# Adding the attention mask on VectorE instead of TensorE, and the order of GpSimd's sums in the pipeline behind it

## The chip, the cores and the metric

One core of one Trainium2 chip. The metric is the device time of one execution in microseconds (us), the median of several runs. TensorE does the matrix products and the transposes, VectorE, ScalarE and GpSimd the element-wise work, and SyncE issues most of the DMAs. In the profile they are PE (PEld for its weight loads), DVE, ACT, POOL and SP.

## The reference

Four small graph networks follow each other on 64 graphs of 128 nodes with 256 features. After each the state goes through `x = layernorm(x + network(x))`.

```python
# first network, three layers l
si, sj = x @ attn_w[l, :d], x @ attn_w[l, d:]
scores = si[:, :, None] + sj[:, None, :] + attn_b[l]
scores = where(scores >= 0, scores, 0.2 * scores)
scores = where(mask, scores, -inf)            # mask: edge or diagonal
agg = softmax(scores) @ x
h = layernorm(x + agg) * g1 + beta1
x = layernorm(h + gelu(h @ W1 + b1) @ W2 + b2) * g2 + beta2
# second: attention as above, of each row only the 16 largest weights kept, then elu
# third: x + x @ (weights[0] + weights[1]).T + sums of rows of a bias table picked by the edge labels
# fourth: scores (h attn) h^T, masked softmax, elu(weights @ h)
```

## The kernel before

The graphs are taken in 16 batches of four (`G = 4`), so that a tile of scores is 128x512 (node by graph and node) and a tile of features 128x1024. Each engine has its own instruction list, written out by hand in the order in which it is to run, and semaphores tie the lists together. Long stretches are hardware loops over steps, each loop body one step (first network) or two (pipeline).

**First network** (`first_network`). There are 48 steps, step `t` being batch `t` mod 16 of layer `t` div 16. Step `t` works on three batches at once: the feed-forward part of `t`, the attention and first layernorm of `t + 1`, and the scores of `t + 2`. On TensorE a step is `up(t)` (the hidden layer, with weights and inputs split in two fp16 halves, so three products for one; among them `turn(t+1)`, transposes of the probabilities), `gather` (probabilities times features), `down` for four graphs; behind the second graph stands `spread(t+2)` and behind the third `heads(t+1)` (transposes of the normalised features for the next `up`). `spread` puts the column scores into rows of a PSUM bank by four transposes (L416), and a fifth product, identity times mask in bf16 (L418), adds the mask there: 0 for an edge and -9e15 for none.

VectorE's step ends with `scores(t+2)` (L569, reads the spread bank), `norm1_end(t+1)` (L616, the normalisation that `heads` waits for), `scores_end(t+2)` (L576, the leaky step on `v`; L579, the maximum), `head_low(t+1)` (L623, the lower fp16 half of what `heads` turned, for which `up(t+1)` waits) and `residual2(t, 0)`. ScalarE takes the exponentials after the maximum. GpSimd does the powers for the layernorms (L252) and the gains: `gain1` is a product (L257) and a sum (L260) of 128x1024, started by the end of `norm1_end`; `gain2` is the same after the second layernorm (L266, L269). In steps 1 to 12 GpSimd also builds masks of later batches.

**The pipeline** (`other_networks`). The second, third and fourth network run as front, middle and back of one pipeline: step `i` has batch `i + 2` in front, `i + 1` in the middle and `i` in the back. VectorE's order in a step: moments of the back's norm `n3`, `less_one` of the front's elu (L1328, on `r2`), 4 of 16 one-hot rows `hots` of the labels (L1274, bf16), the back's normalisation, 8 rows, `less_one` of the back, 4 rows, moments of `n2`, the front's scores, the middle's normalisation, the top-k (`largest`), and so on. The front's elu is the sum of a positive and a negative part: `r2 = u1 + posf + (negf - 1)`. GpSimd adds `u1 + posf` first (`front_sum`, L979) and VectorE then adds `negf - 1` into it. GpSimd's other work in a step: the powers of four norms (`root`, L946), `enter` (L961 and a cast, L965: a new batch comes in) and the sum of the back's elu (`back_sum`, L971). Two of GpSimd's waits in its `step` hold it back until VectorE has written all one-hot rows, and until the middle's normalisation is done.

Of the kernel before, what the change touches and what calls it, by code (L numbers as in the profile page):

```python
# [5 lines left out]
F32, F16, BF16, I32 = mybir.dt.float32, mybir.dt.float16, mybir.dt.bfloat16, mybir.dt.int32  # L6
# [3 lines left out]
G = 4  # L10
# [18 lines left out]
def first_network(nc, xs, xin, adji2, x2_in, adj2_in, ident, half, bank, x, adj, attn_w, attn_b, w1, b1_down, w2, b2, g1, beta1, g2, beta2, g1_down, beta1_down):  # L29
# [3 lines left out]
    with ctx:  # L33
        def sb(name, shape, dt=F32):
            return ctx.enter_context(nc.sbuf_tensor(name, shape, dt))
# [2 lines left out]
            return ctx.enter_context(nc.semaphore(name))  # L38

        mask = sb("mask", [128, NG, G, N], BF16)  # L40
        identb = sb("identb1", [128, 128], BF16)
        w1h = sb("w1h", [128, L, KD, H], F16)
        w1l = sb("w1l", [128, L, KD, H], F16)
        w2h = sb("w2h", [128, L, KH, D], F16)
# [185 lines left out]
        def _(eng):  # L230
# [3 lines left out]
            eng.affine_select(out=ident[:, :], in_=ident[:, :], compare_op=ALU.not_equal, fill=1.0,  # L234
                              base=0, pattern=[[-1, 128]], channel_multiplier=1).then_inc(const_ready, 1)
            eng.wait_ge(const_ready, 2)
            eng.tensor_copy(identb[:, :], ident[:, :]).then_inc(const_ready, 1)
            eng.memset(one[:, :], 1.0).then_inc(one_ready, 1)
            eng.tensor_scalar(off_diag[:, :], ident[:, :], 1.0, FAR, ALU.subtract, ALU.mult).then_inc(init_chain, 1)
            for tile, src in ((g1b, g1), (betab, beta1), (b2_in, b2), (g2b, g2), (beta2b, beta2)):  # L240
# [168 lines left out]

        @block.tensor  # L410
        def _(eng):
            def spread(s, slot):

                eng.wait_ge(cols_done, 2 * G * (s + 1))
                for g in range(G):
                    eng.matmul(sp[:, g * N:(g + 1) * N], sij[:, G + g:G + g + 1].to_broadcast([128, 128]),  # L416
                               ident[:, :], start=(g == 0), stop=False, is_transpose=True, skip_group_check=True)
                eng.matmul(sp[:, :], identb[:, :], mask[:, slot, :, :].rearrange("p g n -> p (g n)"),  # L418
                           start=False, stop=True, skip_group_check=True).then_inc(spread_ready, 1)

            def turn(s):

# [62 lines left out]
                                         start=(k == 0 and a == 0 and w is w2h), stop=(k == KH - 1 and a == 1))  # L485
                ins.then_inc(ff_ready, 1)

            eng.wait_ge(const_ready, 3)
            eng.wait_ge(mask_chain, 2)
            spread(0, 0)  # L490
            shift(0)
            turn(0)
            gather(0, 0, first=True)
            shift(1)
            heads(0)
            shift(2)
            eng.wait_ge(mask_chain, 2 * NG_FIRST)
            spread(1, 1)

            def step(t, l, first=False, more=2):  # L500
                up(t, l, first, more)
                for g in range(G):
                    down(t, l, g, first)
                    if g == 1 and more >= 2:
                        eng.wait_ge(hb_ready, t + 1)
                        spread(t + 2, (t + 2) & (NG - 1))
                    if g == G - 2 and more >= 1:
                        heads(t + 1)

# [10 lines left out]
        def _(eng):  # L520
# [50 lines left out]
                                         in1=sij[:, 0:G].unsqueeze(2).to_broadcast([128, G, N]),  # L571
                                         op0=ALU.add, op1=ALU.add).then_inc(score_chain, 1)

            def scores_end(s):
                eng.wait_ge(score_chain, 2 * s + 1)
                eng.scalar_tensor_tensor(out=v[:, :, :], in0=v[:, :, :], scalar=SLOPE, in1=v[:, :, :],  # L576
                                         op0=ALU.mult, op1=ALU.max).then_inc(score_chain, 1)
                eng.wait_ge(score_chain, 2 * s + 2)
                eng.tensor_reduce(nm[:, :], v[:, :, :], AX.X, ALU.max, negate=True).then_inc(scores_ready, 1)  # L579

            def recip(s):
# [71 lines left out]
            cols(0, 0, 0, first=True)  # L653
            first_mask(0)
            scores(0, 0)
            scores_end(0)
            eng.wait_ge(cut_in, 16 * 3)
            eng.tensor_scalar(g1c[:, :, :], g1c[:, :, :], WS, None, ALU.mult).then_inc(g1c_ready, 1)
            for g in range(1, NG_FIRST):
# [8 lines left out]
            shift(0)  # L668
            cols(1, 1, 0)
            scores(1, 0)  # L670
            scores_end(1)
            for l in range(1, L):
                shift(l)

            def step(t, first=False, more=2):
                if not first:
                    residual2(t - 1, 1)
                    norm2(t - 1)
                for m in range(KH):
                    gelu_low(t, m)  # L680
                    if COLS_FROM <= m < COLS_FROM + G and more >= 2:
                        cols(t + 2, (t + 2) & (NG - 1), layer(t + 2), [m - COLS_FROM])
                    if m == END2_AT and not first:
                        norm2_end(t - 1)
                    if m == KH - 2 and more >= 1:
                        recip(t + 1)
                if more >= 1:
                    gathered(t + 1, (t + 1) & (NG - 1))
                    norm1(t + 1)
                if more >= 2:  # L690
                    scores(t + 2, layer(t + 2))
                if more >= 1:
                    norm1_end(t + 1)
                if more >= 2:
                    scores_end(t + 2)
                if more >= 1:
                    head_low(t + 1)
                residual2(t, 0, first)
# [11 lines left out]
def wait(eng, sem, value):  # L710

    if not isinstance(value, int) or value > 0:
        eng.wait_ge(sem, value)


def other_networks(nc, xs, xin, adji, x_in, adj_in, ident, half, bank, x, adj, w1g, a1g, w2g, bias, w3, b3_down, attn3, out):
# [3 lines left out]
    with ctx:  # L720
# [164 lines left out]
        def there(s):  # L885
            return not isinstance(s, int) or 0 <= s < NG
# [44 lines left out]
        @block.gpsimd  # L931
        def _(eng):
            eng.memset(bias0, 0.0).then_inc(const_ready, 1)
            eng.memset(pick[:, :, :], 0.0).then_inc(pick_chain, 1)
            eng.tensor_copy(identb[:, :], ident[:, :]).then_inc(const_ready, 1)
            for a in range(3):
                eng.wait_ge(pick_chain, a + 1)
                eng.affine_select(out=pick[:, :, :], in_=pick[:, :, :], compare_op=ALU.not_equal, fill=1.0,
                                  base=4 * a, pattern=[[1, 4], [-1, 32]], channel_multiplier=0)\
                   .then_inc(pick_chain if a < 2 else const_ready, 1)  # L940

            def root(n, s, shift=False):
# [24 lines left out]
            def back_sum(s, total):  # L967
                if there(s):
                    eng.wait_ge(bsum, s + 1)
                    eng.wait_ge(bpos, s + 1)  # L970
                    eng.tensor_tensor(out=total[:, :, :], in0=total[:, :, :], in1=posb[:, :, :], op=ALU.add)\  # L971
                       .then_inc(y_raw, 1)

            def front_sum(s, base):

                if there(s):
                    eng.wait_ge(fpos, s + 1)
                    wait(eng, n2.done, s)
                    eng.tensor_tensor(out=r2[:, :, :], in0=base[:, :, :], in1=posf[:, :, :], op=ALU.add)\  # L979
                       .then_inc(fsum, 1)  # L980

            def step(i, own):
                root(n3, i)
                if there(i + 1):
                    eng.wait_ge(hot_ready, 4 * (i + 1) + 4)
                back_sum(i - 1, y[1 - own])
                root(n2, i + 1)
                if there(i + 1):
                    eng.wait_ge(n2.done, i + 2)
                enter(i + 3, 1 - own)  # L990
                root(n1, i + 3, shift=True)
                root(n4, i - 1, shift=True)
                front_sum(i + 2, u1[own])

            steps(eng, step)


        @block.scalar
        def _(eng):
# [54 lines left out]
            def step(i, own):  # L1054
# [18 lines left out]
                signs(i + 2, fp, fagg, rif, rif_less, fri, posf, fpos, fsum, negf, fneg, u2_raw)  # L1073
# [165 lines left out]
        def _(eng):  # L1239
# [118 lines left out]
            def step(i, own):  # L1358
# [1 line left out]
                if there(b):  # L1360
                    eng.wait_ge(r3_ready, 2 * b + 2)
                moments(b, n3, r3, n2.done)
                less_one(f - 1, negf, fexpn, r2, r2, u2_raw, [(fsum, f)])
                hots(m, 0)
                normed(b, n3, r3, u3[own], [(bsum, b - 1), (u3_turned, 2 * b - 2)])
                hots(m, 1)
# [105 lines left out]
```

## Time and profile before

| what | value |
|---|---|
| median of 3 runs | 1879.28 us (1874.56 to 1879.68) |
| the profiled execution | 1874.56 us, its span 1872.8 us |
| busy, share of the span | PE 91%, PEld 65%, DVE 81%, ACT 62%, POOL 43% |
| mean granted clock of TensorE | 0.963 of full speed |
| first network, pipeline | to about 1270 us, from there to the end |

The span goes from the first to the last instruction of the profiled execution. A busy share is an average over both stages, so each stage has to be read by itself. The granted clock has two levels, full speed (2.4 GHz) and half (1.2 GHz). A line number names the line of the kernel; a helper that is called for several tensors has one line for all.

### The profile page before, as it was taken

To read this page: it belongs to the slowest core of one execution; us is meant where nothing else is said; L and a number is where in the kernel's file an instruction comes from. 1 tells how busy PE (TensorE), PEld (TensorE's weight loads), DVE (VectorE), ACT (ScalarE), POOL (GpSimd) and SP (SyncE) were. 2 spreads that over 40 slices of the span, in tenths; PEclk is the share of its full clock that TensorE was granted. 3 is DMA by queue.
4 is the path that set the end of the run, shared out by engine and by line. 5 is a ranking of instruction groups with operands and counts; after the bars stand their busy time and mean duration, and the time that the engine had idled before them with its cause. 6 is when DMAs were issued, how large, how long until landed. Compare 5 with 4: busy or idle time off the path is not lost. (4 is left out here: it accounts for less than half of the span.)

```text
span 1872.8 us, 38776 instructions
## 1 busy us (share of the span) xinstructions
PE 1702.1 (91%) x10832; PEld 1216.0 (65%) x10832; DVE 1507.6 (81%) x4736; ACT 1156.3 (62%) x2410; POOL 810.9 (43%) x522
## 2 busy tenths in 40 slices
PE   3989999999999999999999999993799888988984
PEld 3666666667777777777777777762576665666752
DVE  4677778888888888888888888864789888888963
ACT  1566765666655556566666555642478766866864
POOL 1254565544444444444444444433244433443422
PEclk9899999999999999999999999995899989999997
DMA  9210100000000000000100000002011101110000
GB/s 296 67 34 17 34 23 11 6 0 0 0 0 0 0 0 0 0 0 0 34 0 0 0 0 0 0 1 69 17 35 40 46 28 40 46 39 29 12 23 34
DMA packets 49420, 45.93 MB, mean 25 GB/s; under 512 B 2400, under 2 KB 47760, under 8 KB 49360
## 3 DMA queue, kind: packets, MB, share of 16 engines
q1 hardware_dynamic: 48240, 42.52, 7.1%
q0 software_dynamic: 400, 1.97, 0.3%
q10 hardware_dynamic: 720, 0.81, 0.2%
q14 instruction: 43, 0.35, 0.1%
q8 instruction: 17, 0.28, 0.1%
HBM read 36.90 MB, written 8.39 MB: 24 GB/s over the span
## 5 line engine op out<-in xcount | busy, mean ns | idle before, releaser
L484 PE MATMUL bank<-w2h,gt 128*128 (+1 forms) x3072 | 528.2, 273 | 0.0
L468 PE MATMUL bank<-ht,w1h 128*128 128x512 f16 x1536 | 457.4, 379 | 1.0 <-DVE gt L628 1.0
L484 PE MATMUL bank<-w2l,gt 128*128 (+1 forms) x1536 | 419.7, 273 | 0.0
L628 DVE TENSOR_TENSOR gt<-bank,gt 128x512 f16<-128x512 f32 x384 | 262.5, 684 | 77.6 <-ACT gt L375 77.6
L484 PEld LDWEIGHTS bank<-w2h,gt 128*128 128x128 f16 x3072 | 301.4, 98 | 35.9 <-issue 0.2
L468 PE MATMUL bank<-ht,w1l 128*128 128x512 f16 x768 | 291.3, 379 | 0.0
L266 POOL TENSOR_TENSOR xs<-z,g2b 128x1024 f32 (+1 forms) x48 | 113.2, 2358 | 403.8 <-DVE z L649 403.8
L361 ACT ACTIVATE ht<-bank 128x512 f16<-128x512 f32 x96 | 52.4, 594 | 346.0 <-PE bank L454 346.0
L372 ACT ACTIVATE bank<-bank,b1c 128x512 f32<-128x512 f32 x384 | 253.6, 660 | 3.9 <-PE bank L468 3.3
L468 PEld LDWEIGHTS bank<-ht,w1h 128*128 (+1 forms) x1536 | 150.3, 98 | 162.5 <-issue 2.7
L375 ACT ACTIVATE gt<-bank 128x512 f16<-128x512 f32 x384 | 229.3, 597 | 12.2
L946 POOL TENSOR_TENSOR n_rstd<-n_ve,half 128x4 f32<-128x4 f32 x64 | 80.4, 1257 | 223.6 <-DVE n_ve L1255 188.3
L589 DVE BATCH_NORM_STATS2 st<-z 128x6 f32<-128x256 f32 x384 | 164.0, 427 | 6.6
L484 PEld LDWEIGHTS bank<-w2l,gt 128*128 128x128 f16 x1536 | 150.7, 98 | 27.8
L252 POOL TENSOR_TENSOR rstd<-ve,half 128x4 f32<-128x4 f32 x96 | 97.9, 1019 | 155.5 <-DVE ve L597 155.5
L560 DVE SCALAR_TENSOR_TENSOR junk<-xs,aw 128x256 f32 (+1 forms) x384 | 145.5, 417 | 21.8 <-SPq L203 21.8
L257 POOL TENSOR_TENSOR hb<-z,g1b 128x1024 f32 (+1 forms) x48 | 119.9, 2497 | 91.9 <-DVE z L616 81.8
L468 PEld LDWEIGHTS bank<-ht,w1l 128*128 (+1 forms) x768 | 75.2, 98 | 90.8 <-issue 0.3
L260 POOL TENSOR_TENSOR hb<-hb,betab (+1 forms) x48 | 113.6, 2366 | 7.2 <-POOL hb L257 6.4
L269 POOL TENSOR_TENSOR xs<-xs,beta2b (+1 forms) x48 | 112.9, 2353 | 7.3 <-POOL xs L266 6.5
L1247 DVE BATCH_NORM_STATS2 n_st<-r 128x6 f32<-128x256 f32 x192 | 81.7, 426 | 29.0 <-issue 17.2
L638 DVE SCALAR_TENSOR_TENSOR z<-bank,hb 128x512 f32<-128x512 f32 x96 | 65.9, 686 | 45.6 <-PE bank L484 41.9
(175 smaller groups left out, 3262.6 us busy)
## 6 DMA issues: line engine op xcount, KB each, us to landing
xs<-in_x SPq DMA_DIRECT2D x16, 512.0 KB, 4.2
xin<-in_x SPq DMA_DIRECT2D x16, 512.0 KB, 3.9
out<-y SPq DMA_DIRECT2D x16, 512.0 KB, 2.9
adji<-in_adj SPq DMA_DIRECT2D x28, 256.0 KB, 2.9
xin<-in_L_gnn_W SPq DMA_DIRECT2D x8, 512.0 KB, 3.6
gt<-in_L_gnn_W SPq DMA_DIRECT2D x2, 1024.0 KB, 17.0
z<-in_adj SPq DMA_DIRECT2D x4, 256.0 KB, 8.7
hb<-in_L_gnn_W SPq DMA_DIRECT2D x1, 1024.0 KB, 9.2
```

What stands on the lines that cost most here:

```text
L252: eng.tensor_tensor(out=rstd[:, :], in0=ve[:, :], in1=half[:, :], op=ALU.pow).then_inc(rstd_ready, 1)
L257: eng.tensor_tensor(out=hb[:, s & 1, :, :], in0=z[:, :, :], in1=wide(g1b, l), op=ALU.mult)\
L260: eng.tensor_tensor(out=hb[:, s & 1, :, :], in0=hb[:, s & 1, :, :], in1=wide(betab, l), op=ALU.add)\
L266: eng.tensor_tensor(out=xs[:, slot, :, :], in0=z2[:, :, :], in1=wide(g2b, l), op=ALU.mult)\
L269: eng.tensor_tensor(out=xs[:, slot, :, :], in0=xs[:, slot, :, :], in1=wide(beta2b, l), op=ALU.add)\
L372: eng.activation(ring[m][:, :], ring[m][:, :], ACT.Gelu, scale=1.0 / WS, bias=b1c[:, l, m:m + 1]).then_inc(gelu_done, 1)
L375: eng.activation(gt[:, 0, m, :], ring[m][:, :], ACT.Copy).then_inc(gh_done, 1)
L468: ins = eng.matmul(ring[m][:, :], w[:, l, k, m * 128:(m + 1) * 128], ht[:, a, k, :], start=(n == 0), stop=(n == 3 * KD - 1))
L484: ins = eng.matmul(pair(ff, g), gt[:, a, k, g * N:(g + 1) * N], w[:, l, k, :], start=(k == 0 and a == 0 and w is w2h), stop=(k == KH - 1 a ...
L560: ins = eng.scalar_tensor_tensor(out=junk[:, a, :], in0=xs[:, slot, g, :], scalar=1.0, in1=aw[:, l, a * D:(a + 1) * D], op0=ALU.mult, op1= ...
L589: eng.bn_stats(st[:, g, :], zt[:, g, :]).then_inc(chain, 1)
L628: eng.tensor_tensor(out=gt[:, 1, m, :], in0=ring[m][:, :], in1=gt[:, 0, m, :], op=ALU.subtract)\
```

## The change

In the first network, `spread` no longer adds the mask: it is four plain transposes, and the waits for the mask and for `hb_ready` go from TensorE's list, with the bf16 identity that the product needed. The mask is added on VectorE in `scores_end`, by a tensor_tensor of 128x512 (fp32 scores, bf16 mask, both in SBUF) between the leaky step and the maximum. Since the mask comes after the leaky step, it isn't scaled by the slope any more; the softmax of it is the same.

In the pipeline, the front's elu is added in the other order. VectorE's `less_one` makes `r2 = u1 + (negf - 1)`, and GpSimd's `add_pos` adds `posf` to `r2` afterwards. In GpSimd's step this sum stands second, behind `root(n3)`; then come `enter`, the back's sum and the other powers. The two waits for the one-hot rows and the middle's normalisation are gone. The semaphores `fsum` and `u2_raw` change places.

```diff
             def spread(s):
                 eng.wait_ge(cols_done, 2 * G * (s + 1))
                 for g in range(G):
-                    eng.matmul(sp[:, g * N:(g + 1) * N], sij[:, G + g:G + g + 1].to_broadcast([128, 128]),
-                               ident[:, :], start=(g == 0), stop=False, is_transpose=True, skip_group_check=True)
-                eng.matmul(sp[:, :], identb[:, :], mask[:, slot, :, :].rearrange("p g n -> p (g n)"),
-                           start=False, stop=True, skip_group_check=True).then_inc(spread_ready, 1)
+                    ins = eng.transpose(sp[:, g * N:(g + 1) * N], sij[:, G + g:G + g + 1].to_broadcast([128, 128]),
+                                        ident[:, :])
+                ins.then_inc(spread_ready, 1)
...
                     if g == 1 and more >= 2:
-                        eng.wait_ge(hb_ready, t + 1)
-                        spread(t + 2, (t + 2) & (NG - 1))
+                        spread(t + 2)
...
+            def scores_end(s, slot):
+                eng.wait_ge(score_chain, 3 * s + 1)
                 eng.scalar_tensor_tensor(out=v[:, :, :], in0=v[:, :, :], scalar=SLOPE, in1=v[:, :, :],
                                          op0=ALU.mult, op1=ALU.max).then_inc(score_chain, 1)
+                eng.wait_ge(score_chain, 3 * s + 2)
+                eng.tensor_tensor(out=v[:, :, :], in0=v[:, :, :], in1=mask[:, slot, :, :], op=ALU.add)\
+                   .then_inc(score_chain, 1)
+                eng.wait_ge(score_chain, 3 * s + 3)
                 eng.tensor_reduce(nm[:, :], v[:, :, :], AX.X, ALU.max, negate=True).then_inc(scores_ready, 1)
...
             def step(i, own):
                 root(n3, i)
-                if there(i + 1):
-                    eng.wait_ge(hot_ready, 4 * (i + 1) + 4)
-                back_sum(i - 1, y[1 - own])
+                add_pos(i + 1, r2, fsum, posf, fpos, u2_raw)
+                enter(i + 3, 1 - own)
+                add_pos(i - 1, y[1 - own], bsum, posb, bpos, y_raw)
                 root(n2, i + 1)
-                if there(i + 1):
-                    eng.wait_ge(n2.done, i + 2)
-                enter(i + 3, 1 - own)
                 root(n1, i + 3, shift=True)
                 root(n4, i - 1, shift=True)
-                front_sum(i + 2, u1[own])
...
-                less_one(f - 1, negf, fexpn, r2, r2, u2_raw, [(fsum, f)])
+                less_one(f - 1, negf, fexpn, u1[1 - own], r2, fsum, [(n2.done, f - 1)])
```

## Rows read from the trace of the kernel before

**Rows 1.** The page's slices, 46.8 us each: busy tenths, granted clock in tenths.
```profile
PE   3989999999999999999999999993799888988984
PEclk9899999999999999999999999995899989999997
```

**Rows 2.** Timeline of TensorE, one step: start us, us, engine, line, operation.
```profile
619.82 0.38 PE L418 MATMUL bank<-mask,identb 128*128 x1
620.04 0.27 PE L484 MATMUL bank<-w2h,gt 128*128 x1
...
622.66 1.04 PE L454 MATMUL bank<-ident,z 128*128 128x128 f32 x8
...
626.15 0.59 PE L468 MATMUL bank<-ht,w1h 128*128 128x512 f16 x2
```

**Rows 3.** Timeline of VectorE in the same step.
```profile
622.43 0.68 DVE L576 SCALAR_TENSOR_TENSOR v<-v 128x512 f32<-128x512 f32 x1
623.15 0.69 DVE L579 TENSOR_REDUCE nm<-v 128x4 f32<-128x512 f32 x1
623.93 1.29 DVE L623 TENSOR_TENSOR ht<-bank,ht 128x512 f16<-128x512 f32 x2
```

**Rows 4.** Timeline of VectorE, one step of the pipeline.
```profile
1606.76 1.38 DVE L1264 TENSOR_SCALAR u<-r,n_mv,n_rstd 128x256 f32<-128x256 f32 x4 [0.21 <-POOL n_rstd L946]
1608.06 1.70 DVE L1274 TENSOR_SCALAR hot<-labt 128x512 bf16<-128x512 bf16 x8
...
1611.62 0.88 DVE L1247 BATCH_NORM_STATS2 n_st<-r 128x6 f32<-128x256 f32 x2
```

**Rows 5.** Timeline of GpSimd in the step of the first network.
```profile
622.89 2.44 POOL L257 TENSOR_TENSOR hb<-z,g1b 128x1024 f32 x1 [1.79 <-DVE z L616]
625.50 2.36 POOL L260 TENSOR_TENSOR hb<-hb,betab  x1 [0.17 <-POOL hb L257]
```

**Rows 6.** Timeline of all engines at the pipeline's start.
```profile
1282.03 2.36 POOL L961 TENSOR_TENSOR r<-xin,xs 128x1024 f32<-128x1024 f32 x1 [2.19 <-ACT u L1050]
...
1282.36 2.58 DVE L1389 TENSOR_TENSOR wm<-y 128x512 f32<-128x512 f32 x1 [2.95 <-DMA hh<-in_L_gnn_bias]
```

**Rows 7.** Waits, 130 to 1200 us: us in total, times, longest.
```profile
PE bank L454 <- DVE z L616: 16.5, 11, 2.1
```

**Rows 8.** Stretches: us, busy per engine, then granted clock, DMA share, GB/s.
```profile
160.00:210.00 50.00, 45.83 (x293) 31.20 (x291) 38.55 (x115) 36.15 (x65) 24.77 (x14) 0.97 0.11 32
210.00:260.00 50.00, 45.82 (x307) 32.05 (x305) 37.29 (x113) 33.43 (x60) 28.35 (x16) 0.97 0.11 31
```

**Rows 9.** Timeline of TensorE, two steps with late masks.
```profile
218.75 1.09 PE L454 MATMUL bank<-ident,z 128*128 128x128 f32 x8 [2.08 <-DVE z L616]
...
222.30 0.59 PE L468 MATMUL bank<-ht,w1h 128*128 128x512 f16 x2
...
245.60 1.90 PE L454 MATMUL bank<-ident,z 128*128 128x128 f32 x8 [2.09 <-DVE z L616]
...
250.81 0.59 PE L468 MATMUL bank<-ht,w1h 128*128 128x512 f16 x2
```

**Rows 10.** Timeline of GpSimd in the step of the pipeline.
```profile
1604.67 1.97 POOL L946 TENSOR_TENSOR n_rstd<-n_ve,half 128x4 f32<-128x4 f32 x1 [0.37 <-DVE n_ve L1255]
1611.78 2.36 POOL L971 TENSOR_TENSOR y<-y,posb 128x1024 f32<-128x1024 f32 x1 [5.15 <-DVE hot L1274]
...
1619.14 2.36 POOL L961 TENSOR_TENSOR r<-xin,xs 128x1024 f32<-128x1024 f32 x1 [3.48 <-DVE u L1264]
1621.44 0.61 POOL L965 CAST lab<-adji 128x512 int32 x1
```

**Rows 11.** Three lines of VectorE: ns of one, min/median/max, first and last start.
```profile
L1252 DVE TENSOR_SCALAR n_ve<-n_mv x64: 168/169/634, 1277.6 to 1865.1; 128x3 f32<-128x3 f32 x64
...
L1305 DVE TENSOR_SCALAR rif_less<-rif x16: 149/1180/1511, 1299.2 to 1787.3; 128x4 f32<-128x4 f32 x16
...
L1274 DVE TENSOR_SCALAR hot<-labt x256: 277/283/290, 1313.7 to 1808.3; 128x512 bf16<-128x512 bf16 x128
```

More of the change, by code:

```diff
@@ L40, in first_network @@
         mask = sb("mask", [128, NG, G, N], BF16)
-        identb = sb("identb1", [128, 128], BF16)
         w1h = sb("w1h", [128, L, KD, H], F16)
@@ L236, in _ @@
             eng.wait_ge(const_ready, 2)
-            eng.tensor_copy(identb[:, :], ident[:, :]).then_inc(const_ready, 1)
             eng.memset(one[:, :], 1.0).then_inc(one_ready, 1)
@@ L411, in _, with spread @@
         def _(eng):
-            def spread(s, slot):
+            def spread(s):
                 eng.wait_ge(cols_done, 2 * G * (s + 1))
                 for g in range(G):
-                    eng.matmul(sp[:, g * N:(g + 1) * N], sij[:, G + g:G + g + 1].to_broadcast([128, 128]),
-                               ident[:, :], start=(g == 0), stop=False, is_transpose=True, skip_group_check=True)
-                eng.matmul(sp[:, :], identb[:, :], mask[:, slot, :, :].rearrange("p g n -> p (g n)"),
-                           start=False, stop=True, skip_group_check=True).then_inc(spread_ready, 1)
+                    ins = eng.transpose(sp[:, g * N:(g + 1) * N], sij[:, G + g:G + g + 1].to_broadcast([128, 128]),
+                                        ident[:, :])
+                ins.then_inc(spread_ready, 1)
             def turn(s):
@@ L486, in down @@
                 ins.then_inc(ff_ready, 1)
-            eng.wait_ge(const_ready, 3)
-            eng.wait_ge(mask_chain, 2)
-            spread(0, 0)
+            eng.wait_ge(const_ready, 2)
+            spread(0)
             shift(0)
@@ L496, in _ @@
             shift(2)
-            eng.wait_ge(mask_chain, 2 * NG_FIRST)
-            spread(1, 1)
+            spread(1)
             def step(t, l, first=False, more=2):
@@ L572, in scores @@
                                          op0=ALU.add, op1=ALU.add).then_inc(score_chain, 1)
-            def scores_end(s):
-                eng.wait_ge(score_chain, 2 * s + 1)
+            def scores_end(s, slot):
+                eng.wait_ge(score_chain, 3 * s + 1)
                 eng.scalar_tensor_tensor(out=v[:, :, :], in0=v[:, :, :], scalar=SLOPE, in1=v[:, :, :],
                                          op0=ALU.mult, op1=ALU.max).then_inc(score_chain, 1)
-                eng.wait_ge(score_chain, 2 * s + 2)
+                eng.wait_ge(score_chain, 3 * s + 2)
+                eng.tensor_tensor(out=v[:, :, :], in0=v[:, :, :], in1=mask[:, slot, :, :], op=ALU.add)\
+                   .then_inc(score_chain, 1)
+                eng.wait_ge(score_chain, 3 * s + 3)
                 eng.tensor_reduce(nm[:, :], v[:, :, :], AX.X, ALU.max, negate=True).then_inc(scores_ready, 1)
@@ L655, in _ @@
             scores(0, 0)
-            scores_end(0)
+            eng.wait_ge(mask_chain, 2)
+            scores_end(0, 0)
             eng.wait_ge(cut_in, 16 * 3)
@@ L670, in _ @@
             scores(1, 0)
-            scores_end(1)
+            scores_end(1, 1)
             for l in range(1, L):
@@ L694, in step @@
                 if more >= 2:
-                    scores_end(t + 2)
+                    scores_end(t + 2, (t + 2) & (NG - 1))
                 if more >= 1:
@@ L965, in enter, with add_pos @@
                     eng.tensor_copy(lab[:, s & 3, :, :], adji[:, b, :, :]).then_inc(lab_ready, 1)
-            def back_sum(s, total):
+            def add_pos(s, total, total_ready, pos, pos_ready, raw):
                 if there(s):
[L969 to L980, printed above, removed]
+                    eng.wait_ge(total_ready, s + 1)
+                    eng.wait_ge(pos_ready, s + 1)
+                    eng.tensor_tensor(out=total[:, :, :], in0=total[:, :, :], in1=pos[:, :, :], op=ALU.add)\
+                       .then_inc(raw, 1)
             def step(i, own):
                 root(n3, i)
-                if there(i + 1):
-                    eng.wait_ge(hot_ready, 4 * (i + 1) + 4)
-                back_sum(i - 1, y[1 - own])
+                add_pos(i + 1, r2, fsum, posf, fpos, u2_raw)
+                enter(i + 3, 1 - own)
+                add_pos(i - 1, y[1 - own], bsum, posb, bpos, y_raw)
                 root(n2, i + 1)
-                if there(i + 1):
-                    eng.wait_ge(n2.done, i + 2)
-                enter(i + 3, 1 - own)
                 root(n1, i + 3, shift=True)
                 root(n4, i - 1, shift=True)
-                front_sum(i + 2, u1[own])
             steps(eng, step)
@@ L1072, in step @@
                 exps(i, vb, nmb, rsb, bscores, bexp)
-                signs(i + 2, fp, fagg, rif, rif_less, fri, posf, fpos, fsum, negf, fneg, u2_raw)
+                signs(i + 2, fp, fagg, rif, rif_less, fri, posf, fpos, u2_raw, negf, fneg, fsum)
                 one_out(i, bs[:, :], bturn, flat(ptb), bturn_done)
```

## The prediction, made before the changed kernel ran

> **What bounds the kernel now.** I read the busy shares and the slices first: up to about 1270 us, where the first network runs, TensorE is 90% busy or more in almost every slice and runs at the full granted clock [rows 1]. So I took one of its 48 steps out of the timeline. The rows to look at are where one piece of TensorE work starts after the other: the mask product of the spread starts at 619.82 and the next product at 620.04, so it costs 0.22 us of TensorE's time; the transposes of `heads` start at 622.66, and `up` of the next step at 626.15, with no idle time in between [rows 2]. TensorE sets the pace, but others are close behind it. `up` waits for `head_low` on VectorE, which runs from 623.93 for 1.29 us, to 625.22 [rows 3]: 0.93 us ahead of need. What stands in front of `head_low` on VectorE is the tail of the scores: the leaky step at 622.43 and the maximum at 623.15. That short queue is where the change puts its new instruction.
>
> The other three networks run from about 1270 us in one software pipeline of 16 batches, where no engine is full and VectorE's order sets the pace: its instructions stand end to end from the second network's moments through the labels to the top-k [rows 4], so a stall among them lengthens the step.
>
> **The change, part by part, first network.** Removed from TensorE: one 128x512 product a step, 0.22 us [rows 2], 48 times: 10 us if TensorE stayed the bound. The wait for `hb_ready` that goes with it costs nothing today, since TensorE has no idle time there. The transposes stay the same four instructions.
>
> Added on VectorE: one 128x512 tensor_tensor a step, between the leaky step and the maximum. Taken alone it lasts like its neighbours, 0.68 us [rows 3], and that would be covered: 0.93 us of lead less 0.68 less the 0.22 that TensorE gains leaves about nothing. But it isn't alone. When `norm1_end` is done, GpSimd starts `gain1`, a 128x1024 product, at 622.89 for 2.44 us, where its twin at 625.50 takes 2.36 [rows 5]. The 0.08 more is a wait: 622.89 + 0.08 = 622.97 is 0.54 us into the leaky step, which reads two operands from SBUF. So GpSimd is already waiting when the leaky step lets go, while the new instruction cannot issue before the leaky step's semaphore, 0.72 us after its start, where the maximum starts today [rows 3]. GpSimd comes first by some 0.2 us, in every step, as both follow from the same end of `norm1_end`.
>
> What happens to a two-operand VectorE instruction that issues under a GpSimd product stands once in the trace: L1389, a 128x512 tensor_tensor with both operands in SBUF, took 2.58 us. It began at 1282.36 under a GpSimd sum that ran from 1282.03 to 1284.39, and ended at 1284.94, 0.55 us after it [rows 6]. The Trainium skill (SBUF — State Buffer, "Who interferes with whom") has the rule: a VectorE instruction with two SBUF inputs and a GpSimd instruction that reads SBUF shut each other out, and whichever issues second waits for the whole of the first. The trace agrees here; by that rule the new instruction waits as in the sum below, and without it the first network would gain up to 10 us.
>
> So: GpSimd ends at 622.89 + 2.44 = 625.33; the new instruction ends 0.55 later, 625.88; the maximum follows 0.04 later and lasts 0.69, 626.61; `head_low` 1.29, 627.90; `up` starts 0.05 after it, 627.95 instead of 626.15 [rows 2, 3, 5, 6]. That is 1.80 us a step. TensorE's 0.22 us goes into the same wait and is worth nothing. The steps with late masks have the same order at this place. 46 steps and the second score of the prologue: 47 x 1.80 = 85 us. Bounds: a gain of 10 us (no blocking), and 85.
>
> The new wait has a follower. TensorE then stands idle near 2 us a step (1.80 + 0.22). Gaps of 2.1 us before `heads` are in the trace 11 times [rows 7], and the granted clock of two stretches there falls to 0.97 [rows 8]. After one such gap, `heads` and what follows up to `up` went from 245.60 to 250.81 at half clock, 5.21 us, and after another from 218.75 to 222.30, 3.55 us [rows 9]: 1.66 us for a fall. Two in eleven of 47 gaps are 9 falls, 14 us. Bounds: none, and one in every gap, 78 us; I take the share that the trace shows, the nearest rows. First network: 85 + 14 = 99 us.
>
> **Second part, the pipeline.** On GpSimd two waits go (for the labels' one-hot rows and for the second normalisation), the front sum moves from the end of a step to a place behind `root(n3)`, and there it works on `r2` after VectorE's `less_one` and not before. The sum keeps its size, 2.4 us, and the number of instructions is the same on every engine; no DMA is moved, but the loads of the next batch, which wait for `enter`, can go earlier. What changes is what GpSimd runs beside. Now its sum `y` starts at 1611.78, behind the last one-hot row, and `enter` at 1619.14, behind the second normalisation [rows 10]. In the changed order all three 2.36 us sums and the 0.61 us cast come from 1606.64 on (1604.67 + 1.97) [rows 10], which is VectorE's stretch of one-hot rows. Those are tensor_scalar instructions with one SBUF input, and how such an instruction fares under a GpSimd sum is seen in two small ones: L1252 takes 169 ns as a rule and 634 at worst, L1305 149 at best and 1180 in the median [rows 11]; the latter's place, 1620.12, is inside `enter`.
>
> Counted through: the front sum runs from 1606.7 to 1609.1; the one-hot rows begin at 1608.06 and lose 1.0 us. If GpSimd gets in after each VectorE instruction, the second row waits for the sum of `enter`, 2.36, another for the cast, 0.6, and one of the last four for `y`, 2.36. Together 6.3 us before the moments that start today at 1611.62 [rows 4, 10]. Against that stand the two stalls of today, 0.47 + 1.03 = 1.5 us, which go [rows 11]: 4.8 us a step. If VectorE keeps its run of rows together, 1.0 is lost there and about 1.8 further on, under the scores' two-operand instructions: 1.3 us a step. Below that, if rows never wait, the step gains 1.5. I take 4.1, nearer the first, since GpSimd gets in behind the leaky step in the first network [rows 5], with something taken off for steps in which VectorE waits for others anyway. 13 steps hold all three sums: 13 x 4.1 = 53 us; bounds -20 and 62.
>
> **Sum.** The profiled execution took 1874.56 us (span 1872.8 and 1.8 around it): 1874.6 + 99 + 53 = 2027 us. It was the fastest of the three runs, 4.7 us under their median of 1879.28. A change is told from none on this kernel from about 0.3%, 6 us.
>
> **Rivals.**
> - Only the first network loses: 1874.6 + 99 = 1974. For it: the one-hot rows are short, 1.70 us for eight [rows 4], and may slip between. Against it: L1305 [rows 11].
> - Only the pipeline loses, the first network is about level because the new instruction does not wait: 1874.6 - 5 + 53 = 1922. For it: the trace has one blocked tensor_tensor, not many. It would need VectorE to win the port at 622.97, for which it is 0.2 us late.
> - The other side, one mechanism: GpSimd's reads and VectorE's do not shut each other out in these pairs. Then the stalls of today go in the pipeline (13 x 1.5 = 20 us) and TensorE gains 8 us: 1847. It decides when the new instruction lasts under 0.9 us, as then the lead of 0.93 us covers it. L1389 speaks against it.
> - The change does nothing: the added 0.68 is just covered and the order in the pipeline has slack: 1875.
>
> **How the numbers follow.** Both parts lose, 62%, 2027 us, its own range 1985 to 2080. First network only 20%, pipeline only 8%, faster 7%, level 3%. The range goes from 1945 to 2085: its lower end takes in the case of the first network alone, its upper end 4.8 us in each of 13 steps and twice the falls of the clock; it leaves out the last three cases and a little above. Slower by over 0.3%: 90%; within: 3%; faster: 7%.
>
> **What would show it.** In the changed profile: the new tensor_tensor with a mean of about 2.7 us, not 0.7; `heads` to `up` longer by 1.8 us with TensorE waiting for VectorE's `ht`; the slices of TensorE below 9 in the first network, its step 26.3 us or more; more stretches at half clock; in the pipeline, one-hot rows with single durations of 1 to 2.6 us, and L1305 near 150 ns. The prediction is wrong if the new instruction lasts 0.7 us, or if the one-hot rows stay at 277 to 290 ns [rows 11].

## The result and the profile after

| kernel | median us | runs |
|---|---|---|
| before | 1879.48 | 4, from 1874.56 to 1880.80 |
| changed | 2027.78 | 4, from 2027.01 to 2027.92 |

The ratio is 1.0793, with a 95% interval from 1.0781 to 1.0807: the change is slower. The profiled execution took 2027.52 us, its span 2025.7 us, 152.9 more than before. The prediction's total was 2027. That it fits is luck: the total hides misses that cancelled, and the trace shows them, so it has to be read stage by stage.

**Where the time went.** The page's slices of the changed kernel, 50.6 us each (compare [rows 1]):

```profile
PE   4889988999999999999999999955889989989984
...
PEclk9999999999999999999999999986888888888887
```

The first network shows a few slices of 8 at its start and no fall of the clock after it; the pipeline now has a clock of 8 tenths in nearly every slice. The end of the first network is the start of its last `gain2` sum, the 48th instruction of one line. In the kernel before (ns of one as min/median/max, then first and last start):

```profile
L269 POOL TENSOR_TENSOR xs<-xs,beta2b x48: 2339/2353/2359, 101.7 to 1268.4; - x38, 128x1024 f32<-128x1024 f32 x10
```

and in the changed one:

```profile
L267 POOL TENSOR_TENSOR xs<-xs,beta2b x48: 2337/2352/2363, 104.6 to 1355.3; - x38, 128x1024 f32<-128x1024 f32 x10
```

So the first network lost 1355.3 - 1268.4 = 86.9 us. The pipeline behind it went from 1872.8 - 1268.4 = 604.4 us to 2025.7 - 1355.3 = 670.4 us, 66.0 more. Such an end is good to some 3 us: the same first network ended at 1268.4, 1271.1 and 1270.7 in the three profiles that have it (before, and p1 and l1 below).

**A step of the first network.** VectorE in the changed kernel, then GpSimd (compare [rows 3, 5]):

```profile
661.03 0.68 DVE L570 SCALAR_TENSOR_TENSOR v<-v 128x512 f32<-128x512 f32 x1
661.86 2.62 DVE L573 TENSOR_TENSOR v<-v,mask 128x512 f32<-128x512 f32 x1
664.51 0.69 DVE L576 TENSOR_REDUCE nm<-v 128x4 f32<-128x512 f32 x1
665.11 1.28 DVE L620 TENSOR_TENSOR ht<-bank,ht 128x512 f16<-128x512 f32 x2
```

```profile
661.48 2.44 POOL L255 TENSOR_TENSOR hb<-z,g1b 128x1024 f32 x1 [1.79 <-DVE z L613]
664.10 2.58 POOL L258 TENSOR_TENSOR hb<-hb,betab  x1 [0.17 <-POOL hb L255]
```

GpSimd's product starts at 661.48 and ends at 663.92. The new instruction issues at 661.86 under it and ends at 664.48, 0.56 us behind it. The sum that follows on GpSimd is now held as well, 2.58 us for 2.36, and it starts while the new instruction still runs. In the list of TensorE's waits, 130 to 1350 us, `up` waits for `head_low` (us in total, times, longest), a row that the kernel before doesn't have:

```profile
PE bank L465 <- DVE ht L620: 72.0, 41, 1.8
```

The page's line for the new instruction, and the stretch from 300 to 1200 us (us, then busy per engine, granted clock, DMA share, GB/s):

```profile
L573 DVE TENSOR_TENSOR v<-v,mask 128x512 f32<-128x512 f32 x48 | 123.9, 2581 | 6.8
...
300.00:1200.00 900.00, 833.73 (x5688) 584.09 (x5687) 812.59 (x2198) 514.26 (x986) 407.55 (x210) 1.00 0.01 3
```

47 of the 48 last over 2.6 us; the first, which has no gain on GpSimd beside it yet, lasts 693 ns. The granted clock of the stretch is 1.00: TensorE's idle time of some 1.8 us a step did not lower the clock here.

**A step of the pipeline.** VectorE in the changed kernel (compare [rows 4]; L1250 is the old L1264, L1260 the old L1274). The row of 1699.96 is the second of the four instructions of the row of 1697.77, shown by itself:

```profile
1696.57 0.89 DVE L1260 TENSOR_SCALAR hot<-labt 128x512 bf16<-128x512 bf16 x4
1697.77 5.56 DVE L1250 TENSOR_SCALAR u<-r,n_mv,n_rstd 128x256 f32<-128x256 f32 x4 [0.30 <-POOL n_rstd L944]
1703.24 1.70 DVE L1260 TENSOR_SCALAR hot<-labt 128x512 bf16<-128x512 bf16 x8
...
1705.99 0.89 DVE L1260 TENSOR_SCALAR hot<-labt 128x512 bf16<-128x512 bf16 x4
...
1713.02 0.69 DVE L1271 TENSOR_TENSOR vf<-bank,ec 128x512 f32<-128x512 f32 x1 [3.19 <-PE bank L1126]
...
1699.96 2.42 DVE L1250 TENSOR_SCALAR u<-r,n_mv,n_rstd 128x256 f32<-128x256 f32 x1
```

GpSimd in the same step (compare [rows 10]):

```profile
1695.58 1.97 POOL L944 TENSOR_TENSOR n_rstd<-n_ve,half 128x4 f32<-128x4 f32 x1 [2.91 <-DVE n_ve L1241]
1697.52 2.37 POOL L969 TENSOR_TENSOR r<-r,posf 128x1024 f32<-128x1024 f32 x1
1699.84 2.40 POOL L959 TENSOR_TENSOR r<-xin,xs 128x1024 f32<-128x1024 f32 x1
1702.19 0.67 POOL L963 CAST lab<-adji 128x512 int32 x1
1706.16 2.93 POOL L969 TENSOR_TENSOR y<-y,posb 128x1024 f32<-128x1024 f32 x1 [3.30 <-DVE y L1314]
```

The power that the back's normalisation waits for ends at 1697.55. GpSimd goes straight on to the front sum, 0.25 us before VectorE's normalisation issues. Of its four instructions the first stands under the front sum and the second under `enter`; the second starts at 1699.96 and ends at 1702.38, 0.14 behind `enter`. The row of four takes 5.56 us, where it took 1.38 [rows 4]. The one-hot rows behind it keep their old durations, 1.70 for eight and 0.89 for four, and it is GpSimd that waits for them: its sum `y` takes 2.93 instead of 2.36.

TensorE in that step, and the group of L1118 in the step of [rows 4] in the kernel before (there L1132):

```profile
1703.38 1.97 PE L1081 MATMUL bank<-ident,u 128*128 128x128 f32 x8 [3.54 <-DVE u L1250]
1705.14 3.42 PE L1118 MATMUL bank<-wa,u1t 128*128 128x2 f32 x16
1708.42 3.76 PE L1166 MATMUL bank<-u3t,wb 128*128 128x512 f32 x4
...
1609.61 1.85 PE L1132 MATMUL bank<-wa,u1t 128*128 128x2 f32 x16
```

It waits 3.54 us for the normalised features, and the products behind the wait run at half clock (granted clock 0.50 from 1703.4 to 1712.0 us): 3.42 us for a group that took 1.85 before. So the spread of the front's scores comes late, and VectorE waits for it in turn, 3.19 us at 1713.02. The two waits in the changed kernel, 1420 to 2000 us, then in the kernel before, 1340 to 1850 us:

```profile
PE bank L1081 <- DVE u L1250: 57.6, 16, 6.5
DVE vf L1271 <- PE bank L1126: 44.4, 13, 4.8
...
PE bank L1095 <- DVE u L1264: 23.0, 6, 4.5
DVE vf L1285 <- PE bank L1140: 7.8, 5, 3.0
```

Three lines of VectorE over the whole run (ns of one: min/median/max); the second and third answer to [rows 11]:

```profile
L1250 DVE TENSOR_SCALAR u<-r,n_mv,n_rstd x128: 400/407/2452, 1412.9 to 1985.5; 128x256 f32<-128x256 f32 x128
L1260 DVE TENSOR_SCALAR hot<-labt x256: 277/282/2453, 1399.7 to 1960.7; 128x512 bf16<-128x512 bf16 x128
L1291 DVE TENSOR_SCALAR rif_less<-rif x16: 150/152/155, 1385.0 to 1937.7; 128x4 f32<-128x4 f32 x16
```

**A gain that hides in the pipeline's sum.** In the kernel before, the list of VectorE's waits has this row, in which the profile names nothing that VectorE waits for:

```profile
DVE n_st L1247 <- issue: 17.2, 8, 2.5
```

It stands at the first two instructions of a step, four times in the run; the loop goes back to its start four times. One of the four, in VectorE's timeline:

```profile
1635.60 0.43 DVE L1247 BATCH_NORM_STATS2 n_st<-r 128x6 f32<-128x256 f32 x1 [2.49 <-issue]
1637.82 0.43 DVE L1247 BATCH_NORM_STATS2 n_st<-r 128x6 f32<-128x256 f32 x1 [1.79 <-issue]
```

The changed kernel has no such row. The experiments below separate this gain from the loss.

### The profile page after: what moved, and what is told of

Read it like the earlier page. It is cut to its first block and busy times, and to the rows that moved or that the text cites. A ratio compares the mean times of both kernels' runs of the same rounds, so it can differ in the third digit from the quotient of the medians.

```text
span 2025.7 us, 38710 instructions
## 1 busy us (share of the span) xinstructions
PE 1761.3 (87%) x10784; PEld 1244.9 (61%) x10784; DVE 1671.9 (83%) x4784; ACT 1158.4 (57%) x2410; POOL 829.7 (41%) x521
## 3 DMA queue, kind: packets, MB, share of 16 engines
q0 software_dynamic: 400, 1.97, 0.3%
## 5 line engine op out<-in xcount | busy, mean ns | idle before, releaser
L1081 PE MATMUL bank<-ident,u 128*128 128x128 f32 x384 | 67.0, 332 | 86.8 <-DVE u L1250 60.9
L573 DVE TENSOR_TENSOR v<-v,mask 128x512 f32<-128x512 f32 x48 | 123.9, 2581 | 6.8
L258 POOL TENSOR_TENSOR hb<-hb,betab (+1 forms) x48 | 124.8, 2599 | 7.2 <-POOL hb L255 6.4
L1081 PEld LDWEIGHTS bank<-ident,u 128*128 128x128 f32 x384 | 55.1, 172 | 104.1 <-DVE u L1250 64.0
```

What stands on the lines that cost most here:

```text
L258: eng.tensor_tensor(out=hb[:, s & 1, :, :], in0=hb[:, s & 1, :, :], in1=wide(betab, l), op=ALU.add)\
L573: eng.tensor_tensor(out=v[:, :, :], in0=v[:, :, :], in1=mask[:, slot, :, :], op=ALU.add)\
L1081: ins = eng.transpose(banks[k][:, g * N:(g + 1) * N], src[:, g, k * 128:(k + 1) * 128], ident[:, :])
```

## Experiments

Each was timed beside the kernel before (ratios with 95% intervals). The span is that of the profiled execution.

| run | what | median us | ratio | span us |
|---|---|---|---|---|
| m1 | mask part alone | 1940.02 | 1.031 [1.029, 1.034] | 1936.8 |
| p1 | pipeline part alone | 1956.46 | 1.039 [1.037, 1.042] | 1956.5 |
| m2 | m1, leaky step writes to PSUM | 1855.75 | 0.986 [0.984, 0.988] | 1854.1 |
| m3 | m1, GpSimd's gain after the maximum | 1856.26 | 0.986 [0.984, 0.988] | 1854.6 |
| l1 | before, six small writes ahead of the loop | 1854.77 | 0.987 [0.984, 0.990] | 1853.9 |
| q0 | m2 and the pipeline part | 1944.61 | 1.035 [1.032, 1.038] | 1940.1 |
| q2 | q0, GpSimd's sums after the normalisation | 1886.45 | 1.004 [1.003, 1.005] | 1882.5 |
| q3 | q0, TensorE kept busy through its wait | 1919.30 | 1.021 [1.018, 1.024] | 1917.5 |
| q4 | m2, GpSimd's two waits gone | 1859.37 | 0.989 [0.987, 0.991] | 1857.1 |
| b1 | m2, `enter` later | 1848.08 | 0.983 [0.981, 0.985] | 1845.4 |

**The parts alone (m1 and p1).** m1 has the diff's lines of `spread` and `scores_end` and the pipeline of before; p1 has the other half.

> The first network's part of the change alone, the pipeline as before. The changed kernel's first network ends 87 us later than before. If the two parts add up: 1879 + 87 = 1966 us, the new tensor_tensor again at 2.6 us. If part of the loss comes only from both together: under 1950.

> The pipeline's part alone, the first network as before. If the parts add up: 1879 + 66 = 1945 us, with the normalisation of the back (four tensor_scalar) at 5.6 us in a step. If the pipeline's loss hung on the first network's state: nearer 1900.

m1 came out at 1940.02, under what the first theory expected: its first network ends at 1356.0, 87.6 us later than before, but its pipeline takes 580.8 us instead of 604.4. p1 came out at 1956.46; its first network ends at 1271.1 and its pipeline takes 685.4. p1 is 11 us over the 1945 that it would be if the parts added up. So each part alone loses, and something in m1's pipeline gave 23.6 us back. p1 still has the unexplained wait of VectorE:

```profile
DVE n_st L1235 <- issue: 17.2, 8, 2.6
```

m1 has none. What sets m1 apart in VectorE's part of the pipeline is only where the loop stands: the mask part puts more instructions into VectorE's list ahead of it, seven by the trace (four additions, two register operations, one wait). That became the theory for run l1, which puts six there.

**Is it the exclusion, or one instruction more? (m2 and m3).** By exclusion is meant that an instruction of VectorE and one of GpSimd shut each other out. m2 takes away the second operand in SBUF, where the tiles of both engines lie, by letting the leaky step write to the bank of the spread in PSUM, where TensorE's products go. m3 takes away the GpSimd product that runs at the same time: `gain1` waits until the maximum of the scores is done (the last step but one, which has no scores left, does without it).

```diff
-                eng.scalar_tensor_tensor(out=v[:, :, :], in0=v[:, :, :], scalar=SLOPE, in1=v[:, :, :],
+                lk = sp[:, :].rearrange("p (g n) -> p g n", g=G)
+                eng.scalar_tensor_tensor(out=lk, in0=v[:, :, :], scalar=SLOPE, in1=v[:, :, :],
...
-                eng.tensor_tensor(out=v[:, :, :], in0=v[:, :, :], in1=mask[:, slot, :, :], op=ALU.add)\
+                eng.tensor_tensor(out=v[:, :, :], in0=lk, in1=mask[:, slot, :, :], op=ALU.add)\
```

```diff
                 eng.wait_ge(z_ready, s + 1)
+                if late:
+                    eng.wait_ge(scores_ready, s + 2)
```

> The first network's part alone, but the leaky step writes its result into the PSUM bank of the spread and the new tensor_tensor reads it there: same engine, same place, same size, one SBUF operand instead of two. Theory (GpSimd and a VectorE instruction with two SBUF operands shut each other out): the tensor_tensor falls to 0.7 us and the time to 1872 to 1883. Rival (a further instruction and a further semaphore in front of head_low cost it): no change against the mask part alone, 1966.

> The first network's part alone with both operands in SBUF, but GpSimd waits for the maximum before its product gain1. Theory: the tensor_tensor lasts 0.7 us, gain1 starts some 1.7 us later and nobody waits for it: 1872 to 1885. Rival (the further instruction): 1966 or more, since gain1 is later too.

Both came out alike, 1855.75 and 1856.26 us, some 16 us under the ranges expected of them. The line of the new instruction in m2, and then in m3:

```profile
L574 DVE TENSOR_TENSOR v<-bank,mask 128x512 f32<-128x512 f32 x48 | 33.2, 692 | 6.8
```

```profile
L576 DVE TENSOR_TENSOR v<-v,mask 128x512 f32<-128x512 f32 x48 | 33.2, 693 | 6.8
```

692 ns where it was 2581, by either way of separating it from GpSimd. The first networks end at 1272.0 and 1271.5, some 84 us earlier than in m1. The exclusion is the cause; that one instruction more on VectorE costs is refuted. The product that TensorE is spared is worth nothing that can be seen: with m2's first network the six profiles of m2, q0, q2, q3, q4 and b1 end it at 1269.4 to 1273.3, with that of the kernel before the three named above at 1268.4 to 1271.1. So the gain of m2 over before lies in the pipeline (582.1 us for 604.4), as in m1, and that is what the ranges lacked.

**The place of the loop (l1).** The kernel before with six one-column writes that nothing reads, ahead of the pipeline's loop on VectorE:

```diff
+            for k in range(6):
+                eng.memset(pad[:, k:k + 1], 0.0)
             moments(0, n1, r1, r1_ready)
```

> The kernel before with nothing changed but six memsets of one column on VectorE between the first network and the pipeline (0.4 us of work). The mask part alone, with the tensor_tensor at 0.7 us, took 27 us off the time, where TensorE's products are worth 10 at most; the pipeline, whose code is the same, got 22 us shorter, and VectorE's eight waits for issue behind the loop's end (17.2 us in all) were gone. Theory (they hang on where the loop stands in VectorE's instruction list, and the mask part moved it by six rows): the waits for issue go, 1855 to 1862 us. Rival (the first network leaves the pipeline in another state, or TensorE's list matters): no change, 1880.

1854.77 us: six instructions more and 1.3% less time; the pipeline takes 1853.9 - 1270.7 = 583.2 us for 604.4, and the waits for nothing are gone from VectorE's rows. So a gain of some 22 us comes from where the loop stands in VectorE's list, and not from what is computed. That the changed kernel's gain is the same one rests on its waits being gone as well, where p1, without the mask part, still has them. That the wait is one for instructions to be loaded is likely but not shown by a run. The Trainium skill (Runtime: NRT & Kernel Launch, "Instruction fetch mechanics") says that instructions are fetched in blocks of 256, and that a taken branch to a place outside the blocks held waits for a fetch; the places of the waits in the trace, at the start of a pass, agree with it.

**The two losses add up (q0).** The mask part as in m2, with the change's pipeline part; here the first network is level, and the pipeline's loss can be taken apart.

> The whole change, but with the leaky step's result in PSUM. The first network then costs nothing, and the pipeline's part stands alone in a list without the waits for issue. If the parts add up: 1856 + 88 (670.4 us of the changed pipeline against 582.1) = 1944 us. If the pipeline's loss is what the part alone showed: 1856 + 74 = 1930.

1944.61 us, 88.9 over m2. That is the pipeline part's price with the loop in its better place in both; the spans of the changed kernel say the same, 670.4 - 582.1 = 88.3. In the place of before the price is 685.4 - 604.4 = 81.0 (p1), and the better place is then worth 685.4 - 670.4 = 15.0 and not 22.3: how the 66.0 split depends on which of the two is taken first.

**Which sum shuts out what (q2).** GpSimd's three sums wait until the back's normalisation is done.

```diff
                 root(n3, i)
+                if there(i):
+                    eng.wait_ge(n3.done, i + 1)
                 add_pos(i + 1, r2, fsum, posf, fpos, u2_raw)
```

> As the run with the whole change and the leaky step in PSUM, but GpSimd waits for the back's normalisation before its three sums, so that they fall on the one-hot rows instead. Theory (the sums shut out the normalisation's tensor_scalar, and a run of VectorE instructions that has begun keeps GpSimd out until it ends): the normalisation is back at 1.4 us, the rows stay near 0.28 us each, 1860 to 1895. Rival, as in the prediction (GpSimd gets in after each row, and a row then waits for a whole sum): single rows of 2.4 us, 1856 + 13 x 4.8 = 1918 or more.

1886.45 us: 58 of the 89 us are back. The normalisation in q0 and then in q2 (us in total, mean ns):

```profile
L1251 DVE TENSOR_SCALAR u<-r,n_mv,n_rstd 128x256 f32<-128x256 f32 x128 | 103.3, 869 | 5.5 <-POOL n_rstd L945 4.8
```

```profile
L1253 DVE TENSOR_SCALAR u<-r,n_mv,n_rstd 128x256 f32<-128x256 f32 x128 | 44.1, 408 | 5.5 <-POOL n_rstd L945 4.9
```

The front sum now meets the one-hot rows, which is what the prediction had counted on. GpSimd, then VectorE, in one step of q2:

```profile
1582.58 5.55 POOL L970 TENSOR_TENSOR r<-r,posf 128x1024 f32<-128x1024 f32 x1 [1.82 <-DVE u L1253]
```

```profile
1582.28 1.70 DVE L1263 TENSOR_SCALAR hot<-labt 128x512 bf16<-128x512 bf16 x8
1583.89 1.21 DVE L1317 SCALAR_TENSOR_TENSOR y<-negb,u 128x1024 f32<-128x1024 f32 x1
1585.03 0.89 DVE L1263 TENSOR_SCALAR hot<-labt 128x512 bf16<-128x512 bf16 x4
1588.17 0.89 DVE L1236 BATCH_NORM_STATS2 n_st<-r 128x6 f32<-128x256 f32 x2 [2.25 <-POOL r L970]
```

It is GpSimd that loses: its sum starts at 1582.58, is kept out by eight rows, `less_one` (L1317) and four rows, which end at 1585.92, and ends at 1588.13, 2.21 us behind the last row. In these rows GpSimd does not get in after each VectorE instruction. What remains of the loss is then a plain wait of the moments for the late front sum:

```profile
DVE n_st L1236 <- POOL r L970: 33.7, 15, 2.3
```

33.7 us, against 1886.45 - 1855.75 = 30.7 over m2. The other order of the elu on VectorE, which q2 keeps, was not run by itself.

**How much of it is the clock (q3).** In q0, 26 products of the identity with itself into a bank that is overwritten afterwards keep TensorE busy while it waits for the normalisation. They add work and change no output.

```diff
-                    eng.wait_ge(src_ready, s + 1)
                     wait(eng, bank_free, free_count)
+                    for _ in range(fill):
+                        eng.matmul(banks[0][:, 0:N], ident[:, :], ident[:, :], start=True, stop=True)
+                    eng.wait_ge(src_ready, s + 1)
```

> As the run with the whole change and the leaky step in PSUM, but TensorE does 26 further products of 128x128 (identity by identity, not used) while it waits for the back's normalised features. It shows what part of the loss is TensorE at half clock after its wait. Theory (the stall of 4.2 us on VectorE is the first half, and the half clock behind it the other): the clock stays full there, 25 to 45 us less than that run. Rival (the clock hides behind VectorE anyway): no gain, or a loss of up to 3 us a step.

1919.30 us, 25.3 under q0. The stretch from 1300 to 1800 us in m2, q0 and q3 (the number before the DMA share is the granted clock):

```profile
1300.00:1800.00 500.00, 446.44 (x2458) 323.40 (x2459) 436.44 (x1560) 363.82 (x904) 198.06 (x173) 0.95 0.10 33
```

```profile
1300.00:1800.00 500.00, 435.14 (x2104) 316.34 (x2105) 410.73 (x1323) 310.42 (x769) 176.72 (x152) 0.84 0.10 30
```

```profile
1300.00:1800.00 500.00, 472.52 (x2901) 366.82 (x2902) 437.57 (x1413) 325.21 (x819) 186.89 (x157) 0.96 0.10 31
```

With the clock back at 0.96, 63.6 us of the 88.9 remain, and what the added products cost is in them: the half clock that follows from TensorE's wait is worth at least 25 us, and at most 63.6 are left for the exclusion itself. This 25 and the 58 of q2 overlap, as q2 takes the wait away too.

**The waits or the order? (q4).** m2 without GpSimd's waits for `hot_ready` and `n2.done`, with the order of the sums and of the elu as before.

> The mask part with the scores in PSUM (1855.75 us by itself) and, of the pipeline part, only this: GpSimd's two waits, for the one-hot rows and for the middle's normalisation, are gone; its order of sums and VectorE's order of the elu stay as in the kernel before. Theory (it is the place of the front sum behind root(n3), ahead of the back's normalisation, that costs, not the loss of the waits): the sum y starts behind the back's normalisation at the earliest, is kept out by the run of one-hot rows, and enter falls earlier, under the scores' two-operand steps (up to 1.4 us lost a step), while the wait of rif_less (1.05 us) goes: 1850 to 1868 us, the normalisation at 400 ns and one-hot rows at 280 ns in the median. Rival (the two waits kept GpSimd out of VectorE's way and are what the change lost): over 1900 us, with the normalisation or the rows above 1 us.

1859.37 us, 3.6 over m2. Three lines of VectorE in q4:

```profile
L1286 DVE SCALAR_TENSOR_TENSOR vf<-mkf,vf 128x512 f32<-128x512 bf16 x16 | 34.0, 2127 | 0.5
...
L1283 DVE SCALAR_TENSOR_TENSOR vf<-vf 128x512 f32<-128x512 f32 x16 | 15.4, 963 | 0.6
...
L1300 DVE TENSOR_SCALAR rif_less<-rif 128x4 f32<-128x4 f32 x16 | 2.4, 152 | 0.0
```

`enter` comes earlier and shuts out the mask step of the front's scores instead (2127 ns; 692 in m2), and in part the leaky step before it (963; 692 in m2), while `rif_less` falls from 1203 ns in m2 to 152: 16 x 1.44 + 16 x 0.27 = 27.4 us lost and 16 x 1.05 = 16.8 won, 10.6 net, of which 3.6 show. So the two removed waits cost next to nothing here. With q2, which puts the sums behind the normalisation and gets 58 us back, it is the front sum's new place, ahead of the normalisation and with `enter` behind it, that loses.

**A version that beats both (b1).** m2, with `enter` waiting for `rif_less`.

```diff
-                if there(i + 1):
+                if there(i + 2):
+                    eng.wait_ge(fri, 2 * (i + 2) + 2)
+                elif there(i + 1):
                     eng.wait_ge(n2.done, i + 2)
```

> The mask part with the scores in PSUM (1855.75 us by itself) and the pipeline of before, where enter on GpSimd waits for rif_less of VectorE and no longer for the end of the middle's normalisation. Theory (today rif_less waits 1.05 us under enter, in 13 steps): 1843 us, rif_less at 150 ns in the median. Rival (enter only moves its exclusion to another two-operand instruction behind rif_less, or the moments of n1 come late): 1853 us or more, with rif_less at 150 ns and another VectorE line longer than in the kernel with the mask part.

1848.08 us, between the two: `rif_less` is at 152 ns, and a line of the top-k takes part of it back. That line in m2, then in b1:

```profile
L1317 DVE SCALAR_TENSOR_TENSOR vf<-vf,top 128x128 f32<-128x128 f32 x64 | 18.2, 347 | 0.6
```

```profile
L1319 DVE SCALAR_TENSOR_TENSOR vf<-vf,top 128x128 f32<-128x128 f32 x64 | 29.0, 511 | 0.6
```

Won 16.8, given back 10.8: 6.0, and 7.7 measured. b1 takes 1.7% less time than the kernel before, of which the place of the loop alone gives 1.3% (l1), and 8.9% less than the changed one.

## Why the prediction came out as it did

- **First network, 85 us: right, in mechanism and size.** GpSimd's product first, the new instruction done 0.56 us behind it, `up` late by 1.8 us: the trace shows each, m2 and m3 show that it is the meeting with GpSimd that costs, and 86.9 us were lost. A step grew from 24.53 to 26.48 us, 1.95 where 1.80 was forecast. That TensorE's 0.22 us is worth nothing held too.
- **First network, 14 us for the clock: wrong.** The idle time did appear, but the granted clock was 1.00 from 300 to 1200 us. From 130 to 300 us it was 0.96, 0.98 before, which is worth some 3 us by an estimate (0.02 x 170), so next to nothing is left for this term. The forecast read 2.1 us as the length of each of the 11 gaps, where it is the longest and the mean is 16.5 / 11 = 1.5 [rows 7]; and the share of falls was carried over from steps in which late masks were built ([rows 9]) to steps without them.
- **Pipeline, 53 us: the sign right, the step that gave it wrong.** The prediction took the one-hot rows for the victims and counted that GpSimd gets in after each of them. By its own sign (rows that stay at 277 to 290 ns) that is refuted: their median is 282 ns in the changed kernel, three of the 256 are over 300, and a run of them holds GpSimd's sum for 5.55 - 2.36 = 3.2 us (q2). The victim is the back's normalisation, which the prediction passed over, although its own numbers held it: GpSimd free at 1604.67 + 1.97 = 1606.64 [rows 10], the normalisation at 1606.76 [rows 4], 0.12 us later. An instruction started by GpSimd's own last result comes after what GpSimd does next if that can go on at once, here by 0.25 us. The rows whose durations the prediction used for tensor_scalar instructions [rows 11] were those of tiny ones; one of 128x256 took 2.42 us under `enter`. The Trainium skill (SBUF — State Buffer, "Who interferes with whom") counts tensor_scalar among the operations that can take both ports, when their operands meet its conditions, and then shut GpSimd out or be shut out. The 2.42 us show the shutting out; whether the instruction took both ports no run here shows.
- **Pipeline, what hung on it: missed.** TensorE's wait of 3.5 us for the normalisation, the half clock behind it (q3: 25 us) and VectorE's wait for the late spread were not in the sum. The loss is 88.3 us (81.0 with the loop where it stood before), not 53, and over the upper bound of 62.
- **Not foreseen: 22.3 us gained** (604.4 - 582.1; 15.0 if it is counted after the loss), as the loop stands some instructions further on in VectorE's list (l1).
- **The stall of `rif_less` goes: right**, 152 ns for 1180.
- **The sum.** 85 + 14 + 53 = 152 was forecast; 86.9 + 88.3 - 22.3 = 152.9 was measured. The pipeline's term was 35 too low, and the absent clock term and the loop's place took 36 back: the total is right by luck. The range's upper end doesn't follow from what is named for it: 4.8 us in 13 steps and twice the falls of the clock give 1874.6 + 85 + 28 + 62 = 2050, not 2085. Of the signs named for it, the new instruction's mean, the `ht` waits and the step (26.48 us) came; TensorE's slices went below 9 only at the start, as 9 begins at 90% and the steady steps have 833.73 / 900 = 93%; more half clock came in the other stage; slow one-hot rows came only as rare maxima.

Open: why a run of one-hot rows holds GpSimd out while it gets in between the normalisation's instructions, and, as said, what the waits at the start of the loop's passes are for.

## What to carry to other kernels

Before an instruction is put on VectorE, or a GpSimd instruction is moved, write down what both engines run in that microsecond, with the operands: in this kernel who issued second waited out the whole of the other, so a 0.69 us instruction cost 2.6. The first suspect is the VectorE instruction that waits for GpSimd's last result, as GpSimd's next instruction gets ahead of it. For the mask addition a PSUM operand (m2) or a later start on GpSimd (m3) cured it; for the normalisation a later start won back 58 us of 89 (q2). And measure each part alone: a total that fits can be made of two errors, and a change of a few instructions can move a loop to a better or worse place by more than what it computes is worth.

## What the runs showed of the hardware

- Six one-column writes ahead of a hardware loop on VectorE made this kernel 1.3% faster (l1); waits of up to 2.5 us at the start of its passes were gone.
- Twelve 128x512 bf16 one-hot instructions in a run, with `less_one` between them, held a GpSimd sum for 3.2 us (5.55 in place of 2.36), where the two-operand mask addition lost to GpSimd's product in 47 of 48 steps (2.6 us in place of 0.69).
- Idle time of about 1.8 us in each 26.5 us step left the granted clock at 1.00 from 300 to 1200 us; a wait of 3.5 us in the pipeline was followed by half clock (0.50 from 1703.4 to 1712.0 us).
